# Two layers of a graph network: gathers on one engine instead of three queues, and sums moved from ScalarE to VectorE

## The chip, the cores and the metric

The kernel runs on one core of a Trainium2 chip. The metric is the time of one execution on the device, in microseconds. The core has five engines with instruction streams of their own: TensorE (PE), VectorE (DVE), ScalarE (ACT), GpSimd (POOL) and SyncE (SP). SP, ACT and POOL also issue DMA transfers. Engines wait for each other by semaphores.

## The reference

Four graph layers work on one node matrix `x` (6250 nodes, 128 columns) and one list of 200,000 edges, sorted by destination. Each layer takes `h = relu(layernorm(x))` and adds its result to `x`:

```python
# layer 1: mean of the neighbours' rows, then a linear map of [h, mean]
x = x + concat([h, segment_mean(h[src], dst)]) @ W.T + b
# layer 2: gated differences
theta = h[dst] - h[src]
w = sigmoid(relu(theta @ W1 + b1) @ W2 + b2)
x = x + segment_sum(w * theta, dst) + indeg * (h @ W4 + b4)
# layer 3: mean of relu(h @ Wp.T + bp) over neighbours, linear maps, elu, normed, residual
# layer 4: eight relations, one 128x128 weight each
all_h = einsum('ni,rio->rno', h, weight)
x = x + segment_sum(all_h[etypes, src] * norm, dst) + h @ loop_weight
```

The code counts layers from 0: its layers 1 and 3 are layers 2 and 4 here.

## The kernel before

**Tiles and groups.** 128 edges make a tile, four tiles a group (391 groups, the last with three tiles). A gather is an indirect DMA that brings the 128 source rows of one tile from a table in HBM into a slot of a ring in SBUF. In layer 2 the table `tab_hp` has 256 columns (a projected row for the hidden layer and `h` itself) and the ring has 7 slots of one group each. In layer 4 the table `tab_rel` has a row of 128 columns for each node and relation, and the ring has 10 slots.

**The order of the work.** One list, `plan`, is written by the host program, and each engine goes through it in order and does the entries that are its own. `plan_edges(layer)` writes a layer turn by turn. In a turn of layer 2 the tuple `steps` names the entries and how many groups each runs behind:

```python
steps = ((1, expand), (4, scatter), (2, hidden), (2, gates), (0, gather), (0, fetch_window), (3, onehot),
         (0, onehot_t))
```

For one group these are, in the order in which the data passes: `gather` (POOL, L1627) and `fetch_window` (SP, L1564 to L1568: the destinations of the group's edges, spread over all partitions, into one of three buffers, and a window of destination rows); `onehot_t` (DVE, L2177) compares destinations with the partition's node; `expand` (PE, L2876) multiplies by that one-hot and so brings the destination's rows; `hidden` (DVE, L2187 and L2192) subtracts the gathered rows, takes the relu and multiplies by the gate's weights; `gates` (ACT, L1878 four times with a running sum, then the sigmoid L1883); `onehot` (DVE, L2056, four times) makes one-hots weighted by the gate; `scatter` (PE, L2814) sums into the destination window in PSUM. When the last group of a window is done, ACT, PE and DVE add the window to an accumulator. A slot of the ring is free when its group's scatter is done. Node work of the next layers is spread over the turns.

Layer 4 gathers groups 94 to 390 in turns of `gather`, `onehot` and `scatter` (PE, L2811). PE multiplies dense packs of the first tiles in between (`plan_dense3`: DVE L2102 and L2103 make comparisons, PE L2748 counts, ACT L1843 copies, PE L2760 multiplies by `h`) until the packs are used up, some three quarters through the turns. Layers 1 and 3 make dense packs too and gather 99 groups each.

**Tiles fetched row by row.** `SINGLES` names groups whose last tile isn't gathered by POOL: in layer 2 each 13th group from group 14 by SP and each 33rd from group 39 by ACT; in layer 4 each 11th from the 14th by SP and each 33rd from the 42nd by ACT. For such a tile `single_rows` issues 128 DMAs of one row each, 12 a turn on SP (L1548) and 4 a turn on ACT (L1828), after loading the rows' offsets into registers (L1544 on SP). They fill one of two buffers for each queue. `single_copy` (L1555 on SP) waits for all 128 and for the group's slot, and copies the buffer into the slot. PE and, in layer 2, DVE wait for that copy too. The indices of these tiles are loaded by SP ahead of each of the two layers (40 and 33 DMAs) and turned into offsets by DVE (`single_offsets`).

## Time and profile before

| | us |
|---|---|
| Median of three runs (6467.77 to 6489.12) | 6469.66 |
| The profiled execution | 6471.23 |
| Its span, from the first to the last instruction | 6469.4 |
| PE busy in the span | 4106.0 (63%) |
| POOL busy | 3582.3 (55%) |
| DVE busy | 2974.1 (46%) |
| ACT busy | 1549.6 (24%) |

The shares are means over the whole span, which has stages of very different make. The granted TensorE clock was 0.784 of full speed on average. Instructions that issue DMAs or load registers aren't counted as busy, so SP has no row.

### The profile page before, as it was taken

To read this page: it belongs to the slowest core of one execution; us is meant where nothing else is said; L and a number is where in the kernel's file an instruction comes from. 1 tells how busy PE (TensorE), PEld (TensorE's weight loads), DVE (VectorE), ACT (ScalarE), POOL (GpSimd) and SP (SyncE) were. 2 spreads that over 40 slices of the span, in tenths; PEclk is the share of its full clock that TensorE was granted. 3 is DMA by queue.
4 is the path that set the end of the run, shared out by engine and by line. 5 is a ranking of instruction groups with operands and counts; after the bars stand their busy time and mean duration, and the time that the engine had idled before them with its cause. 6 is when DMAs were issued, how large, how long until landed. Compare 5 with 4: busy or idle time off the path is not lost.

```text
span 6469.4 us, 94542 instructions
## 1 busy us (share of the span) xinstructions
PE 4106.0 (63%) x22079; PEld 3091.6 (48%) x22089; DVE 2974.1 (46%) x9885; ACT 1549.6 (24%) x5718; POOL 3582.3 (55%) x3813
## 2 busy tenths in 40 slices
PE   4888994544455455455555487758788888886222
PEld 2444554544444444454545344425566666665222
DVE  7987764544444444444545533334444333332112
ACT  5554433222222222222322201122011111110000
POOL 4355535555555555555555466645666666665444
PEclk7899997666766667666667688879899999997556
DMA  3243434444444444444444455534111111111111
GB/s 104 88 133 121 146 117 140 128 126 121 127 126 126 121 125 125 124 122 120 124 122 130 129 168 167 174 119 168 43 45 44 44 43 45 44 45 41 33 48 38
DMA packets 333866, 671.58 MB, mean 104 GB/s; under 512 B 84472, under 2 KB 185404, under 8 KB 323836
## 3 DMA queue, kind: packets, MB, share of 16 engines
q0 software_dynamic: 151712, 361.28, 20.5%
q1 hardware_dynamic: 171980, 299.37, 14.1%
q10 hardware_dynamic: 9616, 4.86, 0.3%
q8 instruction: 183, 3.00, 0.2%
q14 instruction: 375, 3.07, 0.2%
HBM read 544.53 MB, written 113.38 MB: 102 GB/s over the span
## 4 chain that ended last, share of the span: by engine, by line
SPq 44%; issue 27%; PE 17%; DVE 6%; another core or an unknown queue 3%; ACT 2%; DMA 1%; DVEq 0%; ACTq 0%; POOL 0%
SPq L1548 33%; PE ps L2853 8%; SPq L1544 7%; PE ps L2838 3%; PE ps L2818 2%; SPq L1568 2%; PE ps L2697 1%; DVE tmp L2147 1%; SPq L1564 1%; DMA third<-dst_flat 1%; ACT h L1806 1%; DVE oneh L2062 0%; SPq L1565 0%; DVE turned_words L2148 0%
## 5 line engine op out<-in xcount | busy, mean ns | idle before, releaser
L1627 POOL DMA_INDIRECT rows<-tab_rel,third x1154 | 1145.7, 993 | 838.5 <-PE ps L2811 341.8
L1627 POOL DMA_INDIRECT rows<-tab_hp,idx_src x1092 | 1049.5, 961 | 809.0 <-PE ps L2814 404.5
L2876 PE MATMUL ps<-third 128*128 128x128 f32 x3126 | 657.9, 376 | 1128.7 <-issue 687.8
L1627 POOL DMA_INDIRECT rows<-tab_h,idx_src x790 | 776.9, 983 | 675.1 <-PE ps L2818 350.7
L2876 PEld LDWEIGHTS ps<-third 128*128 128x128 f32 x3126 | 568.3, 272 | 1209.4 <-issue 735.3
L1878 ACT ACTIVATE turned_words<-turned_words 128x128 f32<-128x128 f32 x1563 | 463.7, 298 | 1651.0 <-issue 842.4
L2853 PE MATMUL ps<-third,h 128*128 128x385 bf16 (+1 forms) x3626 | 777.7, 343 | 98.2 <-issue 72.2
L2177 DVE TENSOR_SCALAR third<-third,win_node 128x512 f32<-128x512 f32 x391 | 198.5, 508 | 1177.5 <-DMA third<-dst_flat 1133.0
L2811 PE MATMUL ps<-oneh,rows 128*128 128x128 f32 x2374 | 387.5, 315 | 471.5 <-DMA rows<-key 239.1
L2811 PEld LDWEIGHTS ps<-oneh,rows 128*128 128x128 f32 x2374 | 346.3, 223 | 531.0 <-issue 390.7
L1627 POOL DMA_INDIRECT third<-tab_hp,idx_src x432 | 414.2, 959 | 308.4 <-PE ps L2814 145.3
L2748 PE MATMUL ps<-third 128*128 128x408 f32 (+3 forms) x1368 | 528.1, 529 | 67.9 <-issue 30.5
L2853 PEld LDWEIGHTS ps<-third,h 128*128 128x128 bf16 x3626 | 356.9, 102 | 377.8 <-issue 150.6
L1806 ACT CAST h<-ps 128x504 f32 (+12 forms) x848 | 376.5, 476 | 417.3 <-PE ps L2838 364.1
L2814 PE MATMUL ps<-rows,oneh 128*128 128x129 f32 x2240 | 444.7, 363 | 16.1 <-issue 14.5
L2056 DVE TENSOR_SCALAR oneh<-iota_b,dst_rel,gate 128x128 f32<-128x128 f32 x1563 | 437.6, 353 | 17.0 <-issue 10.3
L2814 PEld LDWEIGHTS ps<-rows,oneh 128*128 128x128 f32 x2240 | 421.8, 279 | 15.4 <-issue 13.6
L2056 DVE TENSOR_SCALAR oneh<-iota_b,dst_rel,third 128x128 f32<-128x128 f32 x1187 | 326.1, 360 | 165.3 <-PE ps L2811 114.4
L2760 PE MATMUL ps<-acc,h 128*128 128x120 f32 (+3 forms) x2842 | 366.8, 285 | 51.8 <-issue 33.4
L2102 DVE TENSOR_SCALAR third<-iota_b,turned_words 128x128 f32<-128x128 f32 x260 | 82.7, 318 | 678.4 <-PE ps L2748 308.1
L2748 PEld LDWEIGHTS ps<-third 128*128 128x128 f32 x1368 | 261.0, 203 | 259.6 <-issue 148.3
L2760 PEld LDWEIGHTS ps<-acc,h 128*128 128x128 f32 x2842 | 348.8, 201 | 68.7 <-issue 41.7
(306 smaller groups left out, 5893.1 us busy)
## 6 DMA issues: line engine op xcount, KB each, us to landing
third<-dst_flat SPq DMA_DIRECT2D x390, 256.0 KB
third<-tab_hp SPq DMA_DIRECT2D x3712, 1.0 KB
cnt_d<-h SPq DMA_DIRECT2D x37, 1568.0 KB
h<-cnt_d SPq DMA_DIRECT2D x37, 1568.0 KB
key<-tab_rel SPq DMA_DIRECT2D x3200, 0.5 KB
tab_rel<-third SPq DMA_DIRECT2D x49, 512.0 KB
third<-tab_hp ACTq DMA_DIRECT2D x1408, 1.0 KB
rows<-tab_rel,third POOLq DMA_INDIRECT x1154
```

Source lines behind the costliest of these rows:

```text
L1544: _, begins = nc.values_load_multi_w_load_instructions(idx_single[layer][at:at + 1, r0:st["r1"]], engines=[sp.engine], min_val=0, max_val= ...
L1548: sp.dma_start(to[r0 + r:r0 + r + 1, :].bitcast(mybir.dt.uint8), flat[bass.ds(begin, size)].rearrange("(o b) -> o b", o=1)).then_inc(full. ...
L1627: pool.indirect_dma_start(out=to[:, t, 0:n], out_offset=None, in_=table[:, :], in_offset=bass.IndirectOffsetOnAxis(ap=idx[:, col:col + 1], ...
L1806: act.copy(counts[:, slot, q0:q1, bass.ds(off, w)], v).then_inc(s_cev.handle, 1)
L1878: last = act.activation(v, v, ACT.Copy, accum_out=zed[:, sl, t:t + 1])
L2056: last = dve.tensor_scalar(oneh[:, g % NONE_F, t, :], iota_b[:, :], dst_rel[:, col:col + 1], by, ALU.is_equal, ALU.mult)
L2748: last = pe.matmul(ps[bank][:, 0:(q1 - q0) * w], srow3[:, slot, :], pairs3[:, slot, q0 * w:q1 * w], start=st["start"], stop=st["stop"])
L2760: last = pe.matmul(ps[4][:, 0:width], h[:, q, :], weights3[:, q, 0:width], start=q == 0, stop=q == nb - 1)
L2811: last = pe.matmul(far3_banks[v % 3][:, 0:P], rows[:, slot, t, :], oneh[:, g % NONE_F, t, :], start=start, stop=stop)
L2814: last = pe.matmul(far_banks[v % 2][:, 0:P + 1], oneh[:, g % NONE_F, t, :], rows_hp[slot][:, t, P:2 * P + 1], start=start, stop=stop)
L2853: last = pe.matmul(ps[st["bank"]][0:width, 0:n_part], counts[:, u % 2, q, 0:width], h3[:, q, 0:n_part], start=q == 0, stop=q == nb - 1)
L2876: last = pe.matmul(ps_t[sl][:, t * P:(t + 1) * P], onehT[:, sl, t * P:(t + 1) * P], pwin[:, st["v"] % 2, :], start=True, stop=True)
```

## The change

No tile is fetched row by row any more: `SINGLES`, its buffers, semaphores, index loads, offsets and waits go, and POOL gathers all four tiles of each group in layers 2 and 4. The sums over the hidden columns, which ACT made by four activations with a running sum, are made by one reduction of DVE (`gate_sums`), which stands behind the one-hots of the group before and ahead of the next `onehot_t`; ACT keeps the sigmoid. In a turn's order `gather` and `fetch_window` now stand ahead of `gates`. The packs of dense tiles stay as they are.

```diff
-SINGLES = {1: (("sp", 14, 13, 12, 0), ("act", 39, 33, 4, 2)), 3: (("sp", 14, 11, 12, 0), ("act", 42, 33, 4, 4))}
...
-            singles, pace, single_of, single_full, n_moved = {}, {}, {}, {}, {}
-            for who, first, step, load, lead in SINGLES.get(layer, ()):
-                singles[who] = list(range(g0 + first, ng - 8, step))
-                pace[who] = load, lead
-                single_of.update((g, (who, j)) for j, g in enumerate(singles[who]))
-
-            def single_rows(g):
-                for who in singles:
-                    load, lead = pace[who]
-                    for j, at in enumerate(singles[who]):
-                        r0 = (g - (at - lead + (-P // load) - 1)) * load
-                        if 0 <= r0 < P:
-                            free = None
-                            if r0 == 0:
-                                assert s_rowoff.value
-                                single_full[who, j] = s_single[layer, who][j % 2].up(16 * P)
-                                free = n_moved[singles[who][j - 2]] if j > 1 else None
-                            plan.append(("single_rows", dict(layer=layer, who=who, j=j, r0=r0, r1=min(P, r0 + load), free=free,
-                                                             offsets=s_rowoff.value if r0 == 0 else 0)))
-                        if lead and g == at - lead:
-                            single_copy(at)
-
-            def single_copy(g):
-                who, j = single_of[g]
-                n_moved[g] = s_moved[layer, who][j % 2], s_moved[layer, who][j % 2].up(16)
-                plan.append(("single_copy", dict(layer=layer, who=who, j=j, slot=g % slots, t=tiles[g] - 1, free=slot_free.get(g % slots),
-                                                 full=single_full[who, j])))
 
             def gather(g):
                 if g in n_row:
                     return
                 sl = g % slots
-                n_row[g] = s_row[sl].up(16 * (tiles[g] - (g in single_of)))
-                plan.append(("gather", dict(layer=layer, g=g, slot=sl, free=slot_free.get(sl), n=tiles[g] - (g in single_of))))
-                if g in single_of and g not in n_moved:
-                    single_copy(g)
+                n_row[g] = s_row[sl].up(16 * tiles[g])
+                plan.append(("gather", dict(layer=layer, g=g, slot=sl, free=slot_free.get(sl))))
...
             def hidden(g):
                 n_hid[g] = s_hid.up()
-                plan.append(("hidden", dict(g=g, slot=g % slots, expand=n_expand[g], row=n_row[g], moved=n_moved.get(g), diff=s_diff.up(),
+                plan.append(("hidden", dict(g=g, slot=g % slots, expand=n_expand[g], row=n_row[g], diff=s_diff.up(),
                                             z=n_z.get(g - 2, 0))))
 
+            def gate_sums(g):
+                n_z[g] = s_z.up()
+                plan.append(("gate_sums", dict(g=g, hid=n_hid[g], gate=n_gate.get(g - 2, 0))))
+
             def gates(g):
-                n_z[g], n_gate[g] = s_z.up(), s_gate.up()
+                n_gate[g] = s_gate.up()
                 plan.append(("gates", dict(g=g, hid=n_hid[g], z=n_z[g], gate=n_gate.get(g - 2, 0), one=n_one.get(g - 2, 0))))
...
             if layer == 1:
-                steps = ((1, expand), (4, scatter), (2, hidden), (2, gates), (0, gather), (0, fetch_window), (3, onehot),
-                         (0, onehot_t))
+                steps = ((1, expand), (4, scatter), (2, hidden), (0, gather), (0, fetch_window), (3, onehot),
+                         (2, gate_sums), (2, gates), (0, onehot_t))
             else:
                 steps = ((0, gather), (0, onehot), (0 if layer == 3 else 1, scatter))
...
-                if layer in SINGLES:
-                    single_rows(g0 + turn)
-                    if turn == 1:
-                        plan.append(("single_offsets", dict(layer=layer, at=s_rowoff.up())))
...
-                    with nc.allow_non_contiguous_dma(reason="one index of each partition"):
-                        for k, g in enumerate(single_groups[3]):
-                            t = g * TPG + TPG - 1
-                            sp.dma_start(idx_single[3][k:k + 1, :].bitcast(U32), parked[0][:, t:t + 1].rearrange("p o -> o p")
-                                         ).then_inc(s_rowidx.handle, 16)
                     sp.dma_start(idx_rel, parked[0][:, :]).then_inc(s_late.handle, 16)
...
-                    sp.wait_ge(s_pair.handle, s_pair.value)
-                    sp.wait_ge(s_pack.handle, st["pack"])
-                    for k, g in enumerate(single_groups[1]):
-                        t = g * TPG + TPG - 1
-                        sp.dma_start(idx_single[1][k:k + 1, :], ins["src"][t * P:(t + 1) * P].rearrange("(o e) -> o e", o=1)
-                                     ).then_inc(s_rowidx.handle, 16)
...
-                elif kind == "single_rows" and st["who"] == "sp":
-                    layer, j, r0 = st["layer"], st["j"], st["r0"]
-                    table, full = tables[layer][0], s_single[layer, st["who"]][j % 2]
-                    to = single_at[layer, st["who"]][j % 2]
-                    if st["free"]:
-                        sp.wait_ge(st["free"][0].handle, st["free"][1])
-                    at = row_at_single[layer, st["who"]] + j
-                    if st["offsets"]:
-                        sp.wait_ge(s_rowoff.handle, st["offsets"])
-                    size = 4 * table.shape[1]
-                    flat = table.bitcast(mybir.dt.uint8).rearrange("r b -> (r b)")
-                    _, begins = nc.values_load_multi_w_load_instructions(
-                        idx_single[layer][at:at + 1, r0:st["r1"]], engines=[sp.engine], min_val=0, max_val=(table.shape[0] - 1) * size,
-                        skip_runtime_bounds_check_because="a row's number times its size, with numbers as the gathers use them")
-                    for r, begin in enumerate(begins):
-                        sp.dma_start(to[r0 + r:r0 + r + 1, :].bitcast(mybir.dt.uint8),
-                                     flat[bass.ds(begin, size)].rearrange("(o b) -> o b", o=1)).then_inc(full.handle, 16)
-                elif kind == "single_copy" and st["who"] == "sp":
-                    layer, j, sl = st["layer"], st["j"], st["slot"]
-                    sp.wait_ge(s_single[layer, st["who"]][j % 2].handle, st["full"])
-                    if st["free"]:
-                        sp.wait_ge(st["free"][0].handle, st["free"][1])
-                    sp.dma_start((rows_hp if layer == 1 else rows_at)[sl][:, st["t"], 0:tables[layer][0].shape[1]],
-                                 single_at[layer, st["who"]][j % 2]).then_inc(s_moved[layer, st["who"]][j % 2].handle, 16)
...
-                    for t in range(st["n"]):
+                    for t in range(tiles[g]):
...
-                    if st["layer"] in SINGLES:
-                        for k in range(3):
-                            if st["tab"][k]:
-                                act.wait_ge(s_tab[k].handle, st["tab"][k])
...
-                elif kind == "single_rows" and st["who"] == "act":
...
-                    act.wait_ge(s_hid.handle, st["hid"])
-                    if st["gate"]:
-                        act.wait_ge(s_gate.handle, st["gate"])
-                    for t in range(m):
-                        v = hid[:, sl, t * P:(t + 1) * P]
-                        last = act.activation(v, v, ACT.Copy, accum_out=zed[:, sl, t:t + 1])
-                    last.then_inc(s_z.handle, 1)
...
-                elif kind == "single_offsets":
-                    layer = st["layer"]
-                    n = len(single_groups[layer])
-                    dve.wait_ge(s_rowidx.handle, 16 * sum(len(single_groups[k]) for k in SINGLES if k <= layer))
-                    shift = (4 * tables[layer][0].shape[1]).bit_length() - 1
-                    assert 4 * tables[layer][0].shape[1] == 1 << shift
-                    v = idx_single[layer][0:n, :].bitcast(U32)
-                    dve.tensor_scalar(v, v, shift, None, ALU.logical_shift_left).then_inc(s_rowoff.handle, 1)
...
+                elif kind == "gate_sums":
+                    m, sl = tiles[st["g"]], st["g"] % 2
+                    dve.wait_ge(s_hid.handle, st["hid"])
+                    if st["gate"]:
+                        dve.wait_ge(s_gate.handle, st["gate"])
+                    dve.tensor_reduce(out=zed[:, sl, 0:m], in_=hid[:, sl, 0:m * P].rearrange("p (t f) -> p t f", f=P), axis=AXX, op=ALU.add
+                                      ).then_inc(s_z.handle, 1)
...
-                    if st["moved"]:
-                        dve.wait_ge(st["moved"][0].handle, st["moved"][1])
```

## Rows read from the trace of the kernel before

**Rows 1.** The page's chain that ended last, by line
```profile
SPq L1548 33%; PE ps L2853 8%; SPq L1544 7%; PE ps L2838 3%; PE ps L2818 2%; SPq L1568 2%; PE ps L2697 1%; DVE tmp L2147 1%; SPq L1564 1%; DMA third<-dst_flat 1%; ACT h L1806 1%; DVE oneh L2062 0%; SPq L1565 0%; DVE turned_words L2148 0%
```

**Rows 2.** Busy time by stage (us): layer 2, layer 3, layer 4 dense, layer 4 rest
```profile
1017.00:3597.00 2580.00, 1319.54 (x6925) 1227.35 (x6925) 1207.07 (x3064) 696.29 (x3671) 1463.70 (x1524) 0.69 0.43 124
3597.00:4476.00 879.00, 622.85 (x3105) 356.13 (x3103) 345.15 (x1467) 157.76 (x426) 490.82 (x513) 0.83 0.49 162
4476.00:5913.00 1437.00, 1186.43 (x6548) 888.12 (x6548) 511.28 (x1513) 194.70 (x487) 883.91 (x878) 0.91 0.17 44
5913.00:6469.00 556.00, 157.58 (x836) 145.78 (x834) 108.30 (x372) 7.30 (x13) 261.73 (x276) 0.61 0.16 41
```

**Rows 3.** Waits of SP's queue, 1400 to 3400 us: total, times, longest
```profile
SPq L1555 <- DMA third<-tab_hp: 4.6, 9, 1.0
```

**Rows 4.** Timeline inside layer 2: start, us, engine, line
```profile
2000.62 4.39 SPq L1548 DMA_DIRECT2D third<-tab_hp  x12
...
2004.10 0.94 POOL L1627 DMA_INDIRECT rows<-tab_hp,idx_src  x1 [0.30 <-issue]
...
2005.03 0.00 SPq L1568 DMA_DIRECT2D third<-dst_flat  x1
...
2006.07 4.41 SPq L1548 DMA_DIRECT2D third<-tab_hp  x12
...
2008.26 0.49 DVE L2177 TENSOR_SCALAR third<-third,win_node 128x512 f32<-128x512 f32 x1 [2.92 <-DMA third<-dst_flat]
```

**Rows 5.** Groups by line in layer 2, 1100 to 3500 us
```profile
L1627 POOL DMA_INDIRECT rows<-tab_hp,idx_src x1013 | 973.3, 961 | 747.1 <-PE ps L2814 374.6 <-issue 263.7 <-remote 108.8
...
L2056 DVE TENSOR_SCALAR oneh<-iota_b,dst_rel,gate 128x128 f32<-128x128 f32 x1460 | 408.9, 353 | 14.3 <-issue 9.9 <-ACT gate L1883 4.4
L2192 DVE SCALAR_TENSOR_TENSOR turned_words<-ps,w 128x512 f32<-128x512 f32 x365 | 252.4, 692 | 12.5
L2177 DVE TENSOR_SCALAR third<-third,win_node 128x512 f32<-128x512 f32 x364 | 185.4, 509 | 1101.9 <-DMA third<-dst_flat 1057.7 <-issue 44.0
L2187 DVE TENSOR_TENSOR ps<-ps,rows 128x512 f32<-128x512 f32 x261 | 180.4, 691 | 78.8 <-remote 71.1 <-PE ps L2876 5.2 <-issue 2.4
...
L1878 ACT ACTIVATE turned_words<-turned_words 128x128 f32<-128x128 f32 x1460 | 433.2, 298 | 1550.0 <-issue 820.1 <-DVE turned_words L2192 726.8 <-PE ps L2814 3.1
...
L1883 ACT ACTIVATE gate<-zed,b 128x4 f32<-128x4 f32 x364 | 108.3, 298 | 21.7 <-remote 8.9 <-ACT turned_words L1878 1.5
```

**Rows 6.** Timeline: layer 2's first gather, and its last
```profile
1017.00 0.97 POOL L1627 DMA_INDIRECT rows<-tab_hp,idx_src  x1 [3.99 <-DVEq L2209]
...
3593.22 0.94 POOL L1627 DMA_INDIRECT third<-tab_hp,idx_src  x1 [0.30 <-issue]
```

**Rows 7.** Groups by line: the reductions that DVE makes elsewhere
```profile
L2427 DVE TENSOR_REDUCE n_inside<-acc 128x1 f32<-128x2732 f32 x1 | 3.0, 2999 | 0.0
...
L2365 DVE TENSOR_REDUCE acc<-acc 128x1 f32<-128x69 f32 (+18 forms) x19 | 1.8, 177 | 0.0
```

**Rows 8.** PE's groups: three of layer 4's dense part, then the rest's first
```profile
L2748 PE MATMUL ps<-third 128*128 128x408 f32 (+3 forms) x1368 | 528.1, 529 | 67.9 <-issue 30.5 <-ACT acc L1843 29.4 <-DVE third L2103 7.8
L2760 PE MATMUL ps<-acc,h 128*128 128x120 f32 (+3 forms) x2842 | 366.8, 285 | 51.8 <-issue 33.4 <-ACT acc L1843 17.8
L2811 PE MATMUL ps<-oneh,rows 128*128 128x128 f32 x1736 | 261.9, 296 | 102.8 <-issue 55.6 <-DVE oneh L2056 33.9 <-DMA rows<-key 11.9
...
L2811 PE MATMUL ps<-oneh,rows 128*128 128x128 f32 x638 | 125.6, 367 | 368.7 <-DMA rows<-key 227.2 <-DVE oneh L2056 79.3 <-issue 62.0
```

**Rows 9.** POOL's groups: layer 4's dense part, then the rest
```profile
L1627 POOL DMA_INDIRECT rows<-tab_rel,third x878 | 884.0, 1007 | 563.8 <-issue 224.4 <-PE ps L2811 185.5 <-remote 125.9
...
L1627 POOL DMA_INDIRECT rows<-tab_rel,third x276 | 261.7, 948 | 274.7 <-PE ps L2811 156.3 <-issue 77.8 <-remote 40.6
```

**Rows 10.** Timeline: the last gather of the kernel
```profile
6444.84 0.94 POOL L1627 DMA_INDIRECT rows<-tab_rel,third  x1 [0.30 <-issue]
```

**Rows 11.** Timeline of SP ahead of layer 4
```profile
4253.06 22.06 SPq L1481 DMA_DIRECT2D key<-parked_rel  x33
```

More of the change, by code:

```diff
@@ L919, in scatter @@
                 plan.append(("scatter", dict(layer=layer, g=g, v=v, slot=g % slots, sums=sums, one=n_one[g], row=n_row[g],
-                                             first=first, last=last, add=n_gadd.get(v - banks, added_before if layer == 3 else 0),
-                                             moved=n_moved.get(g))))
+                                             first=first, last=last, add=n_gadd.get(v - banks, added_before if layer == 3 else 0))))
                 if last:
@@ L1411, in general_tensor @@
                     last.then_inc(q["scat"], 1)
-        single_groups, row_at_single = {}, {}
-        for layer in SINGLES:
-            single_groups[layer] = []
-            for who, first, step, *_ in SINGLES[layer]:
-                row_at_single[layer, who] = len(single_groups[layer])
-                single_groups[layer] += range((0, 0, 0, HEAD_END)[layer] + first, ng - 8, step)
         def sync_program(sp):
```

44 lines of the change are left out of this document (2 added, 42 removed).

## The prediction

> **What bounds the kernel now.** I read the page's chain of waits first, then a table of busy time by stage, then who waits for whom in each stage, and last the instructions of a few turns in order of time. The chain is to be read for the engine that holds it: a third of the whole span lies on one line of SP's queue, L1548, which fetches single rows, and 7% on L1544, which loads the rows' numbers into registers [rows 1]. These two lines exist only in layers 2 and 4, so they hold far more than a third of those. The table by stage says that no compute engine is full in layer 2: of 2580 us PE is busy 1320, DVE 1207, POOL 1464 [rows 2]. A stage in which nothing is full is either paced by a queue or by a ring of waits, and the waits tell which: in 2000 us of layer 2 SP's longest wait comes to 4.6 us in total [rows 3]. SP never waits, so it is SP for whom the others wait. The timeline shows how: 12 rows take SP 4.39 us, then comes the fetch of the next destination numbers (L1568), then register loads and the next 12 rows, which begin 5.45 us after the first 12; DVE sits idle 2.92 us until that fetch lands [rows 4]. Over the stage DVE is idle 1102 us ahead of L2177, 1058 of them for that fetch [rows 5]. L2177 runs 364 times in 2400 us, so a group of four tiles takes 6.59 us [rows 5].
>
> POOL would go faster. One gather takes 0.961 us and the next starts 0.30 us after it when nothing is awaited [rows 4, 5]: 1.26 us, 5.04 us for four. It waits because the slots come free late (375 us for PE's scatter, and much of the rest) [rows 5].
>
> Layer 4 has two parts. In the dense part PE is busy 1186 of 1437 us: it is PE's [rows 2], and the awaited row copies cost PE 11.9 us only [rows 8]. In the rest, 556 us with PE busy 158, PE waits 227 us for the copies of fetched rows [rows 2, 8]: SP again.
>
> **What is taken away, layer 2.** All row fetches of SP and ACT, their register loads and index loads go, and SP keeps one fetch a group. POOL then makes 1563 gathers where it made 1524 [rows 2], the 39 others included. What bounds it next: POOL at 1.26 us a gather gives 1563 x 1.26 = 1969 us. PE's 1320 us and DVE's 1207 us plus what it gains lie below that. I add 40 us, 2%, for waits that the seven slots don't hide, an estimate of mine (bounds: nothing, and the rival below). 2009 us against the 2576 from the first gather to the last now [rows 6]: **567 us less**. Without any stretch of a gather (0.94 + 0.30 us each, rows 4) it would be 1938, and 638 less.
>
> DMA is no bound on the way: its share is 0.43 at 6.59 us a group, so 0.43 x 6.59 / 5.04 = 0.56, and layer 3 runs at 0.49 with more bytes a second [rows 2].
>
> **The gates' sums.** ACT loses four activations of 0.298 us a group and keeps the sigmoid of 0.298 [rows 5]; ACT was idle most of the time, so this gives nothing by itself. DVE gains one reduction of 128x512 a group. The trace has none of this size; two others, 128x2732 in 2.999 us and narrow ones (up to 69 columns) in 0.177 [rows 7], bound it from both sides, and the line through them gives 0.177 + 443 x 2.822 / 2663 = 0.65 us. DVE's group is now 4 x 0.353 + 0.692 + 0.509 + 0.691 = 3.30 us [rows 5], then 3.95; all of DVE's layer-2 work is 1207 + 391 x 0.65 = 1461 us, under POOL's 1969. So it costs nothing, covered by POOL's gathers; if that cover were gone it would cost up to 254 us. In DVE's order the reduction stands behind the one-hots of the group before, and behind it is queued the comparison L2177 for the newest group, which PE needs in the next turn: it comes 0.65 us later in a turn of 5.04. The sigmoid waits for the reduction, and the one-hots that need the sigmoid come a turn later.
>
> **A rule that speaks against it.** Gathers meet DVE now: a gather takes 0.948 us in the rest of layer 4, 0.961 in layer 2 and 1.007 in the dense part, where DVE works on wide tiles [rows 5, 9]. The Trainium skill (SBUF — State Buffer, Who interferes with whom) says that DVE's `tensor_scalar` in a two-port mode and descriptor writing by GpSimd shut each other out for a whole instruction, and that a DMA issued elsewhere escapes this, while `tensor_reduce` never contends on this chip. The trace agrees in kind, with 13 to 59 ns a gather. Moving tiles to POOL exposes 72 more gathers to it; at 59 ns that is 4 us. The full lock is a rival below.
>
> **Layer 4, the dense part.** POOL at 4 x (1.007 + 0.30) = 5.23 us a group is below PE's present pace, and PE stays the bound [rows 2, 9]. PE's idle time ahead of its three main lines is 223 us [rows 8]. The 11.9 for copied rows go. Of the 47 behind ACT's copies I take half, since ACT's row fetches stand in its queue ahead of those copies. Of the 119.5 with no named cause and the 33.9 for one-hots I take a third, 51. Sum 12 + 24 + 51 = 87, I take **85 us** (bounds 12 and 223).
>
> **Layer 4, the rest.** 276 gathers are left when the dense part ends [rows 9], and about 8 fetched tiles join them (one group in 11 by SP, one in 33 by ACT): 284 x (0.948 + 0.30) = 354 us. From the last gather's start to the end it is 24.6 us now and stays [rows 10]. 379 us against 556: **177 us less**.
>
> **Between.** The 33 index loads of SP ahead of layer 4 (22 us) go [rows 11]. I cost this at nothing: they run while the last nodes of layer 3 are still being made, and if SP was in fact the late one there the gain is up to their 22 us. Layer 2's own index loads lie under POOL's first gathers, which don't wait for them.
>
> **Sum.** 567 + 85 + 177 = 829 us. The profiled execution took 6471.2 us for a span of 6469.4, 1.6 above the median of 6469.66. 6471 - 829 = 5642; I say **5640**.
>
> **The rivals.**
> *A ring of waits, not POOL, becomes the pace of layer 2.* A group passes L2177, PE's expansion, two DVE operations, the reduction, the sigmoid, the one-hots, the scatter. If handshakes of this ring add 1.85 us to DVE's 3.95, a group takes 5.8 us: 2268 us, 308 less. With the rest as above 6471 - 308 - 85 - 177 = 5900. For it: PE and ACT show much idle time with no named cause. Against it: the steps are spread over five turns, and seven slots leave POOL far ahead.
> *POOL is already the pace, slower.* If POOL's idle time were part of a gather's cost that the profile doesn't show as busy, 72 more gathers would cost 72 x 1.26 = 91 us: 6560. It decides when POOL's true pitch in layer 2 reaches 6.59 / 4 = 1.65 us. Against it: 747 us of idle time in 1013 gathers, half of it with PE as the releaser [rows 5].
> *The lock in full, slower.* If every `TENSOR_SCALAR` of layer 2 held up a gather for its whole length, a group would take 5.04 + 0.51 + 4 x 0.353 = 6.96 us, 2721 in all, 145 more than now. With the one-hots alone (1.41 us) in layer 4, its dense part would take 217 groups (878 gathers and 25 fetched tiles are 226 groups, less the 10 that POOL is ahead) x (5.23 + 1.41) = 1441 us, 4 more, and the rest 71 x (4.99 + 1.41) + 25 = 479, 77 less: 6471 + 145 + 4 - 77 = 6543. It decides from 1.55 us of hold-up a group; the rows show 4 x 13 ns.
> *The change does nothing on the path*, because SP only fills time that something else sets: 6470. Against it: the 1058 us of DVE and 227 us of PE that end on SP's transfers.
>
> **How the numbers follow.** POOL's pace 0.76 (own range 5510 to 5750); the ring 0.16; POOL already the pace 0.03; the lock 0.02; nothing 0.03, half of it within 0.3%, which is about what a measurement of this kernel can tell from no change (20 us). The range takes in the ring: 5500 to 5900. Below lie no stalls and no stretch in layer 2 together with most of PE's idle time. Faster 0.94, same 0.015, slower 0.045.
>
> **What would show it.** In the changed profile POOL's gathers in layer 2 should follow each other at 1.25 to 1.3 us with hardly a wait for PE's scatter, and L2177's successor should run every 5.0 to 5.2 us. DVE should be busy some 0.7 of layer 2, the reduction near 0.65 us. SP should wait for DVE. In layer 4 PE's busy share in the dense part should rise to about 0.87, and the rest should have no gap over 10 us. I am wrong if POOL still waits for PE more than 1 us a group in layer 2, or if the dense part doesn't shorten while the rest does.

## The result and the profile after

The changed kernel takes 5994.5 us (median of 10 runs, 5972.3 to 6007.0) beside 6482.4 for the kernel before (median of 10): a ratio of 0.9247, 95% interval [0.9225, 0.927]. It is 488 us faster where I forecast 829, and 5994.5 lies above the whole range. The profiled execution has a span of 5975.5 us, 494 less than before.

By stage (layer 2, layer 3, layer 4 dense, layer 4 rest; the columns are the times, PE, PEld, DVE, ACT and POOL busy with their instructions, PE's granted clock, DMA share, GB/s), to be set beside [rows 2]:

```profile
1018.00:3303.00 2285.00, 1220.29 (x6899) 1127.53 (x6900) 1409.85 (x3445) 198.97 (x566) 1513.75 (x1562) 0.73 0.49 137
3303.00:4177.00 874.00, 622.84 (x3130) 355.85 (x3128) 351.31 (x1476) 153.72 (x402) 490.38 (x514) 0.85 0.49 164
4177.00:5540.00 1363.00, 1166.47 (x6485) 875.91 (x6486) 511.88 (x1512) 194.10 (x485) 903.26 (x898) 0.93 0.17 44
5540.00:5975.00 435.00, 171.16 (x899) 158.60 (x898) 107.45 (x372) 7.74 (x15) 273.72 (x290) 0.64 0.20 51
```

Layer 2 gave 291 us (2576 to 2285 from the first gather to the last), layer 3 gave 5, the dense part 74, the rest 121: 491 in all. The forecast was 567, 0, 85 and 177. So the shortfall is 276 us in layer 2 and 56 in the rest of layer 4; both are stages whose forecast was a number of gathers times 1.25 to 1.26 us.

The chain that ended last, by line (answers to [rows 1]):

```profile
PE ps L2725 9%; DVE oneh L1925 7%; PE ps L2622 6%; PE ps L2634 5%; PE ps L2683 4%; DVE ps L2061 3%; PE ps L2710 3%; DVE zed L2053 3%; PE ps L2748 3%; DVE third L2046 2%; PE ps L2690 2%; PE ps L2571 1%; PE ps L2686 1%; DVE tmp L2016 1%
```

SP's longest wait, 1400 to 3400 us (total, times, longest; answers to [rows 3]):

```profile
SPq L1480 <- DVE third L2046: 746.7, 111, 15.8
```

SP has all but left the chain, and it waits for DVE now. POOL doesn't stand in the chain at all: it goes through PE and DVE in small pieces. Keep that in mind for what follows. The groups of layer 2, 1100 to 3200 us (L1539 is the gather, L2061 and L2066 the hidden step, L2053 the new sums, L2046 the comparison for the expansion; answers to [rows 5, 7]):

```profile
L1539 POOL DMA_INDIRECT rows<-tab_hp,idx_src x1028 | 998.4, 971 | 516.3 <-issue 281.7 <-remote 214.4 <-PE ps L2686 20.2
...
L1539 POOL DMA_INDIRECT third<-tab_hp,idx_src x408 | 394.4, 967 | 192.0 <-issue 114.2 <-remote 67.7 <-PE ps L2686 10.1
...
L2053 DVE TENSOR_REDUCE zed<-turned_words 128x4 f32<-128x512 f32 x360 | 244.8, 680 | 0.0
L2061 DVE TENSOR_TENSOR ps<-ps,rows 128x512 f32<-128x512 f32 x256 | 178.3, 696 | 465.5 <-remote 371.8 <-PE ps L2748 49.1 <-issue 44.5
L2046 DVE TENSOR_SCALAR third<-third,win_node 128x512 f32<-128x512 f32 x360 | 174.6, 485 | 0.6 <-DMA third<-dst_flat 0.6
...
L2061 DVE TENSOR_TENSOR ps<-ps,third 128x512 f32<-128x512 f32 x104 | 72.4, 696 | 188.2 <-remote 150.5 <-PE ps L2748 23.2 <-issue 14.4
```

The gathers of layer 4's rest, 5540 to 5975 us (answers to [rows 9]):

```profile
L1539 POOL DMA_INDIRECT rows<-tab_rel,third x290 | 274.6, 947 | 141.9 <-issue 84.3 <-remote 38.1 <-PE ps L2683 19.5
```

In layer 2 1436 gathers in 2100 us are 1.462 us each, 5.85 us a group. DVE no longer waits for SP's fetch (0.6 us ahead of L2046), but 465.5 + 188.2 us ahead of L2061, mostly for a releaser that the profile can't place. One such wait, in order of time (start, us, engine, line, and in brackets the idle time ahead of it):

```profile
2093.96 1.16 PE L2748 MATMUL ps<-third 128*128 128x128 f32 x8 [0.55 <-issue]
...
2094.95 1.06 PE L2686 MATMUL ps<-rows,oneh 128*128 128x129 f32 x8
...
2097.30 1.16 PE L2748 MATMUL ps<-third 128*128 128x128 f32 x8 [1.29 <-issue]
...
2101.43 0.95 POOL L1539 DMA_INDIRECT rows<-tab_hp,idx_src  x1 [0.30 <-issue]
2104.69 0.70 DVE L2061 TENSOR_TENSOR ps<-ps,rows 128x512 f32<-128x512 f32 x1 [7.44 <-remote]
2105.01 0.94 POOL L1539 DMA_INDIRECT rows<-tab_hp,idx_src  x1 [2.64 <-remote]
```

DVE waits for an expansion, the first L2748 shown. Its products are over at 2095.1 in the record, yet DVE goes on at 2104.69. POOL waits for the scatter L2686 shown, which frees a slot; it is over at 2096.0, and POOL goes on at 2105.01. The semaphore records have these two signals at 2104.66 and 2104.76, and that of the second expansion, over at 2098.5, at 2104.85: a bunch, 0.7 us after the rows of POOL's last gather have landed (2104.0). It looks like a ring of waits, my rival A, and 5.85 us a group is its 5.8 almost to the digit. The experiments leave such a ring a part of the loss at most.

### The profile page after: what moved, and what is told of

Read it like the earlier page. It is cut to its first block, busy times and chain, and to the rows that moved or that the text cites. A ratio compares the mean times of both kernels' runs of the same rounds, so it can differ in the third digit from the quotient of the medians.

```text
span 5975.5 us, 71688 instructions
## 1 busy us (share of the span) xinstructions
PE 3991.8 (67%) x22079; PEld 2988.0 (50%) x22089; DVE 3182.1 (53%) x10274; ACT 1047.6 (18%) x2592; POOL 3662.2 (61%) x3885
## 4 chain that ended last, share of the span: by engine, by line
PE 37%; DVE 23%; another core or an unknown queue 19%; issue 16%; ACT 2%; DVEq 1%; SPq 1%; DMA 0%; ACTq 0%; POOL 0%
PE ps L2725 9%; DVE oneh L1925 7%; PE ps L2622 6%; PE ps L2634 5%; PE ps L2683 4%; DVE ps L2061 3%; PE ps L2710 3%; DVE zed L2053 3%; PE ps L2748 3%; DVE third L2046 2%; PE ps L2690 2%; PE ps L2571 1%; PE ps L2686 1%; DVE tmp L2016 1%
## 5 line engine op out<-in xcount | busy, mean ns | idle before, releaser
L1539 POOL DMA_INDIRECT rows<-tab_rel,third x1187 | 1177.3, 992 | 616.6 <-issue 326.0
L1539 POOL DMA_INDIRECT rows<-tab_hp,idx_src x1120 | 1086.9, 970 | 565.5 <-issue 306.8
L1539 POOL DMA_INDIRECT rows<-tab_h,idx_src x790 | 774.7, 981 | 679.6 <-PE ps L2690 350.8
L2748 PE MATMUL ps<-third 128*128 128x128 f32 x3126 | 612.2, 357 | 693.9 <-DVE third L2046 396.1
L2748 PEld LDWEIGHTS ps<-third 128*128 128x128 f32 x3126 | 540.9, 260 | 754.0 <-DVE third L2046 424.3
L1539 POOL DMA_INDIRECT third<-tab_hp,idx_src x443 | 427.8, 966 | 209.5 <-issue 123.6
L2686 PE MATMUL ps<-rows,oneh 128*128 128x129 f32 x2240 | 415.1, 333 | 86.8 <-issue 83.5
L2061 DVE TENSOR_TENSOR ps<-ps,rows 128x512 f32<-128x512 f32 x280 | 194.9, 696 | 509.5 <-remote 396.7
L2686 PEld LDWEIGHTS ps<-rows,oneh 128*128 128x128 f32 x2240 | 378.7, 248 | 97.4 <-issue 94.9
L2634 PE MATMUL ps<-acc,h 128*128 128x120 f32 (+3 forms) x2842 | 380.3, 289 | 69.0 <-issue 45.0
L1760 ACT ACTIVATE gate<-zed,b 128x4 f32<-128x4 f32 x391 | 116.3, 297 | 1701.1 <-DVE zed L2053 797.8
L2622 PEld LDWEIGHTS ps<-third 128*128 128x128 f32 x1368 | 261.0, 202 | 238.8 <-issue 144.5
```

The lines of the kernel that those rows point to most:

```text
L1539: pool.indirect_dma_start(out=to[:, t, 0:n], out_offset=None, in_=table[:, :], in_offset=bass.IndirectOffsetOnAxis(ap=idx[:, col:col + 1], ...
L2061: dve.tensor_tensor(out=v, in0=v, in1=rows_hp[st["slot"]][:, 0:m, 0:P], op=ALU.subtract).then_inc(s_diff.handle, 1)
L2622: last = pe.matmul(ps[bank][:, 0:(q1 - q0) * w], srow3[:, slot, :], pairs3[:, slot, q0 * w:q1 * w], start=st["start"], stop=st["stop"])
L2634: last = pe.matmul(ps[4][:, 0:width], h[:, q, :], weights3[:, q, 0:width], start=q == 0, stop=q == nb - 1)
L2686: last = pe.matmul(far_banks[v % 2][:, 0:P + 1], oneh[:, g % NONE_F, t, :], rows_hp[slot][:, t, P:2 * P + 1], start=start, stop=stop)
L2748: last = pe.matmul(ps_t[sl][:, t * P:(t + 1) * P], onehT[:, sl, t * P:(t + 1) * P], pwin[:, st["v"] % 2, :], start=True, stop=True)
```

## The experiments

Layer 2's pace is given as gathers in a stretch of the profile divided into its length. Times are medians. The edits are shown shortened; code beside them that stays is left out.

**A deeper ring of slots, and a third buffer between DVE and PE.**

```
-HP_SLOT = 7
+HP_SLOT = 10
```

> The changed kernel with a ring of 10 row slots in layer 2 instead of 7, nothing else. In the changed kernel a group of layer 2 takes 5.85 us where I forecast POOL's own 5.04. Theory A (the ring of slots sets the pace: a slot comes back 41 us after its gather, over 7 slots): ten slots leave POOL at its own 5.0 to 5.1 us a group, layer 2 falls by some 290 to 315 us, the kernel to about 5690. Theory B (VectorE and TensorE go round a ring of two buffers, one-hot and expanded rows, and POOL only waits because of it): the rows merely lie longer in their slots, layer 2 stays at 5.8 to 5.9 us a group, the kernel at 5990 within 20. Theory C (TensorE is simply full in layer 2, its work takes longer than the records say): as B, no change.

Second kernel, besides:

```
-ps_t = ps[0:2];  onehT: s=2
+ps_t = ps[0:3];  onehT: s=3
-steps = ((1, expand), (4, scatter), (2, hidden), ... (3, onehot), (2, gate_sums), (2, gates), ...
+steps = ((1, expand), (5, scatter), (3, hidden), ... (4, onehot), (3, gate_sums), (3, gates), ...
```

> The changed kernel with ten row slots as in the run beside it, and besides a third buffer in the ring of VectorE and TensorE: one-hots of three groups, a third PSUM bank for the expanded rows, and the steps that read them (hidden, sums, gates, one-hot, scatter) each one turn later. Theory A: as with ten slots alone, about 5690, nothing more from the third buffer. Theory B: two turns now hold 3.35 us of VectorE and about 8.35 us from the one-hot to the expanded rows (2 x 5.85 less 3.35); with three turns to hold them the ring would go at 3.9 us, so POOL's 5.04 us bounds, some 315 us less, about 5680. Theory C: TensorE is as full as before, 5990 within 30.

6006 us (0.9266 [0.9239, 0.9293]) and 5997 us (0.9249 [0.9221, 0.9276]): no change, 1.463 and 1.459 us a gather. Theories A and B fall.

**Less work on the ring.** The sums go back to ScalarE in one kernel; in the other the scatter multiplies two tiles of four.

```
-    (2, gate_sums), (2, gates), (0, onehot_t))
+    (2, gates), (0, onehot_t))      # with ACT's four accumulating copies of the kernel before
```

> The changed kernel with the gates' sums of layer 2 given back to ScalarE, four accumulating copies a group as in the kernel before; all gathers stay on POOL. Theory A (slots): the ring of 7 loses one turn's 0.68 us of VectorE in 41, 0.1 us a group, 5955. Theory B (two buffers): a turn of VectorE is 0.65 us shorter and two groups share one, so 0.33 us a group less, 390 groups, about 128 us, 5865. Theory C (TensorE full): no change, 5990. Theory D (VectorE's turn is all of it): 0.65 us a group, 254 us, 5740.

```
 elif kind == "scatter":
+    m = (m + 1) // 2 if st["layer"] == 1 else m
```

> The changed kernel whose scatter of layer 2 multiplies only two of a group's four tiles into the sums, so half of that matrix product is left out; everything else is issued and waited for as before. A group's four products are recorded with about 1.2 us, so 0.6 us a group of TensorE is gone. Theory A: at most a seventh of it, 0.1 us a group, 5955. Theory B: at most half of it, 0.3 us a group, where a scatter stands between the one-hot and the expanded rows, 5875 to 5990. Theory C (TensorE full): all of it or more, since the work then takes longer than recorded, 0.6 us a group or over, 5750 or less.

6016 us (0.9279 [0.925, 0.9309]) and 5991 us (0.9235 [0.9205, 0.9265]): 1.467 and 1.451 us a gather. D falls, and so does C. The sums on DVE cost nothing on the path, as forecast.

**The same bytes without an index.** Plain transfers of 128 consecutive rows in place of each gather of layer 2 (so the rows are the wrong ones), issued by SP, then by POOL.

```
-pool.indirect_dma_start(out=to[:, t, 0:n], in_=table[:, :], in_offset=...)
+sp.dma_start(rows_hp[slot][:, t, 0:2 * P], table[r0:r0 + P, 0:2 * P])     # second kernel: pool.dma_start
```

> The changed kernel whose rows of layer 2 are fetched by SP with plain transfers of 128 consecutive table rows, four a group, same bytes in the same packets of 1 KB, into the same seven slots: the gather by index is left out, so the rows are the wrong ones; POOL issues nothing in layer 2. Theories A to D have fallen in the four runs before. Theory E: while POOL issues gathers one after another, TensorE's signals to the other engines are held back and come in a bunch some 2.3 us after POOL's last gather ends; without POOL's gathers they come at once, VectorE's own 3.6 us a group (1410 us busy in 391 groups) up to 4.4 bound layer 2, it takes 1410 to 1720 us instead of 2285, the kernel 5120 to 5430. Theory F: TensorE's signals are late by something of TensorE's own, and POOL stops only as a consequence: 5.85 us a group as before, 5990. Theory G: the bytes that move delay them, whoever issues: 5990 too.

> As the run beside it, the same plain transfers of consecutive rows instead of gathers by index in layer 2, but issued by POOL. Theory E: POOL's issuing itself holds TensorE's signals, and reading an index is not needed for it: POOL stops every few groups, the signals come in bunches 2 to 3 us later, a group takes its four issues (about 1.26 us each if a plain one costs POOL what a gather costs, 5.04) and a share of the stop, 5.8 us, the kernel about 5990. If instead only the gather by index does it, POOL's issues go on without stops, 5.04 us a group or less, 5680 or less. Theories F and G: 5990, with the bunches in the run beside it too.

5122 us (0.7917 [0.7894, 0.794]) and 5128 us (0.7915 [0.7892, 0.7937]). The stretch from 1100 to 2300 us with POOL issuing (columns as above):

```profile
1100.00:2300.00 1200.00, 773.90 (x5859) 713.30 (x5860) 1184.18 (x2939) 161.33 (x474) 712.01 (x1336) 0.96 0.72 223
```

POOL's transfers in it, as a group:

```profile
L1541 POOL DMA_DIRECT2D rows<-tab_hp x956 | 509.4, 540 | 347.0 <-PE ps L2690 321.3 <-issue 25.5
```

DVE is full (1184 of 1200 us), 1336 tiles are 334 groups, 3.59 us each. So the ring of DVE and PE, with its two buffers and seven slots, can go at 3.59 us where its signals come at once; its own work isn't the limit at 5.85. The waits of DVE and POOL on an unplaced releaser are gone. F and G fall too: the same bytes from the same queue do no harm, only gathers by index do.

**Everything deeper.** Four PSUM banks of expanded rows, four of their one-hots, six one-hots of the scatter, eight slots.

```
-ps_t = ps[0:2];  onehT: s=2;  oneh[:, g % NONE_F];  HP_SLOT = 7
+ps_t = ps[0:4];  onehT: s=4;  oneh_at[g % 6];       HP_SLOT = 8
-(4, scatter), (2, hidden), (3, onehot)
+(6, scatter), (4, hidden), (5, onehot)
```

> The changed kernel with everything that waits for TensorE's signals in layer 2 made deeper: four PSUM banks of expanded rows instead of two, four slots of their one-hots instead of two, six one-hots of the scatter instead of three, eight row slots instead of seven, the steps that read them two turns later. Theory E: the three groups that go between two of POOL's stops (12 gathers, three one-hots of the scatter) become four or more, so a stop of 2.5 us falls on four groups: (4 x 5.04 + 2.5) / 4 = 5.67 us a group, some 70 us less, 5925, and 5680 if no stop is left. Theory F: the lateness grows with the depth or stays, 5.85 us a group, 5990.

5988 us (0.9247 [0.9225, 0.927]), 1.458 us a gather. Theory E's number fell as well: POOL still stops, for 2.45 us on average after 12 gathers (82 of its 119 runs between two stops in 1100 to 3200 us) and for 3.24 us after 16. That is 0.2 us for each gather since the last stop and looks like a price not shown as busy time, hence theory H; but after runs of 8 or 4 the stop is 2.0 us as well, so it isn't in proportion throughout.

**No work of PE, then no one-hots, then nothing beside the gathers.** Layer 2 without expansion and scatter, a slot coming free by DVE's hidden step; then without DVE's comparisons; then with the gathers alone.

```
 def scatter(g):
+    if layer == 1: return
 def expand(g):
+    if g > 1: return
 def hidden(g):
+    slot_free[g % slots] = (s_hid, n_hid[g])
```

> The changed kernel whose layer 2 leaves out TensorE's part of the group loop: no expansion after the first two groups, no scatter, no far sums; a slot comes free by VectorE's own step (hidden), so POOL waits for VectorE alone. All 1563 gathers by index stay. Theory E (gathers by index hold back TensorE's signals): nothing waits for TensorE any more, POOL goes at its recorded 1.26 us a gather, 5.04 us a group, layer 2 takes some 1970 us instead of 2285 and the kernel about 5680, less some 20 to 40 for the work left out at its ends. Theory H, new since the deeper buffers changed nothing: a gather by index really takes POOL 1.463 us when they follow each other without end (the mean over any 48 gathers of layer 2 is 1.41 to 1.47 us in the changed kernel and in the one with everything deeper), the stops are where the missing 0.2 us a gather shows, and TensorE's waits are only their shadow: 1563 x 1.463 = 2287 us, layer 2 as before, the kernel 5960 to 6000.

```
 def onehot(g):
+    if layer == 1: return
 def onehot_t(g):
+    if g > 1: return
```

> As the run without TensorE's part of layer 2 (there 1563 gathers took 2225 us from the first to the last, 1.423 us each, the kernel 5941), and VectorE's one-hots are left out too: the four comparisons of the scatter and the wide one for the expansion, 1.9 us of VectorE's 3.95 a group; its two hidden steps and the sums stay, and SP's fetch of the destination numbers. Theory H (1.42 to 1.46 us is what a gather by index costs POOL in a long run, whoever works beside it): 2200 to 2240 us for the gathers, the kernel 5900 to 5950. Theory S (VectorE's comparisons hold up the gathers' descriptors, which the recorded length of a gather doesn't show): the gathers go at their recorded 1.26 us, 1970 us, the kernel 5690. The Trainium skill (SBUF — State Buffer, Who interferes with whom) says that tensor_scalar in a two-port mode locks GpSimd out of writing descriptors; by it theory S would hold.

```
 def hidden(g):
+    slot_free[g % slots] = (s_row[g % slots], n_row[g])
+    if g > 1: return
 def gate_sums(g), gates(g):
+    if g > 1: return
```

> As the run beside it, and all of the group loop's work is left out but for its first two groups: in layer 2 POOL gathers 1563 tiles into seven slots and waits only for the rows of the gather seven groups back to have landed; SP fetches each group's destination numbers, nobody reads them. The nodes' own work runs beside it as before. Theory H: still 1.42 to 1.46 us a gather, 2200 to 2280 us, the kernel 5880 to 5960, and the stops are then waits for landed rows. Theory S, or any contention with the compute engines: 1.25 us a gather, 1955 us, the kernel about 5650.

5941 us (0.9201 [0.9171, 0.9232]), 5880 us (0.9089 [0.9062, 0.9116]) and 5873 us (0.9078 [0.9053, 0.9103]). The gathers alone, as groups from 1100 to 3100 us:

```profile
L1560 POOL DMA_INDIRECT rows<-tab_hp,idx_src x1034 | 1106.9, 1070 | 334.1 <-issue 334.1
L1560 POOL DMA_INDIRECT third<-tab_hp,idx_src x408 | 428.2, 1050 | 131.4 <-issue 131.4
```

The same in order of time, around the 174th gather (at 1240.54 us) and late in the layer:

```profile
1238.00 0.94 POOL L1560 DMA_INDIRECT rows<-tab_hp,idx_src  x1 [0.30 <-issue]
1239.25 0.95 POOL L1560 DMA_INDIRECT rows<-tab_hp,idx_src  x1 [0.30 <-issue]
1240.54 1.26 POOL L1560 DMA_INDIRECT rows<-tab_hp,idx_src  x1 [0.34 <-issue]
1242.10 1.11 POOL L1560 DMA_INDIRECT rows<-tab_hp,idx_src  x1 [0.30 <-issue]
...
3000.00 1.10 POOL L1560 DMA_INDIRECT rows<-tab_hp,idx_src  x1 [0.30 <-issue]
3001.40 1.10 POOL L1560 DMA_INDIRECT rows<-tab_hp,idx_src  x1 [0.30 <-issue]
3002.80 1.10 POOL L1560 DMA_INDIRECT rows<-tab_hp,idx_src  x1 [0.30 <-issue]
```

This settles that 1.26 us can't be had. POOL waits for nothing here, beside it run only SP's fetches and some of the nodes' own work (from 2400 to 3100 us PE, DVE and ACT do nothing at all), and a gather still takes 1.387 us (1442 in 2000 us). It isn't so from the start: the first 173 gathers follow each other at 1.253 us without a stop, and then the recorded length grows: from start to start it is 1.35 to 1.45 us over each 40 gathers, and from 2400 us on 1.40, each gather recorded with 1.10. So a run has to be far longer than those of the kernel before to show the price. The rows aren't what piles up meanwhile: they land 2.3 to 4.9 us after their gather starts, before the change of pace and behind it. What does pile up, no run shows.

The changed kernel, though, stops as soon as its first 28 gathers have filled the slots: gathers 41 to 80 take 1.47 us each and 81 to 120 take 1.43, with recorded lengths of 0.95 to 0.96 us. So its stops don't wait for that change of pace, and that they are the same price in another form is argued and not shown. What is shown is a floor: with everything else left out the gathers take 2160 us. From the first gather to the last, with parts left out in this order:

| layer 2 | us | per gather |
|---|---|---|
| forecast from short runs, 1563 x 1.26 | 1969 | 1.26 |
| gathers alone | 2160 | 1.383 |
| with DVE's hidden steps and sums | 2167 | 1.388 |
| with DVE's one-hots | 2225 | 1.424 |
| with PE's part: the changed kernel | 2285 | 1.463 |

Theory S falls: leaving the comparisons out gives 58 us, not 255. H was nearest in all three and too high each time: it named 5960 to 6000, 5900 to 5950 and 5880 to 5960 us, and in the last stops for landed rows, where no gap between two gathers is over 0.9 us. In the kernel without PE's part the stops are there still, and it is DVE that waits for an unplaced releaser, ahead of the second hidden operation (L2074), which waits for DVE's own first one and the sums (waits, 1100 to 3200 us):

```profile
DVE turned_words L2074 <- remote: 577.1, 114, 9.2
...
POOL rows L1547 <- DVE turned_words L2074: 164.0, 59, 6.7
```

**What the price is one of.** The gathers alone, with 64 rows instead of 128; then with 128 rows of 256 B instead of 1 KB (other rows).

```
-out=to[:, t, 0:n], in_=table[:, :], in_offset=...(ap=idx[:, col:col + 1])
+out=to[0:64, t, 0:n], in_=table[:, :], in_offset=...(ap=idx[0:64, col:col + 1])
```

> As the run with the gathers alone (1.40 us each from start to start, without a stop), but a gather of layer 2 fetches 64 rows instead of 128; 1563 gathers as before. If the price is one of rows: 0.70 us each or what issuing takes at least, the gathers 1100 to 1300 us, the kernel 4800 to 5000. If it is one of instructions: 1.40 us, 2160 us, 5870.

```
+out=to[:, t, 0:64], in_=table.rearrange("r (c w) -> (r c) w", w=64)
```

> As the run with the gathers alone, with 128 rows of 256 B instead of 1 KB (so other rows than the reference's). If the bytes set the price: less than 1.25 us each, the gathers under 1950 us. If the number of rows does: 1.40 us, 2160 us, the kernel 5870.

One run each, beside a kernel before that took 6381 us there, so the pace counts and not the time (1100 to 3100 us; 64 rows, then 256 B):

```profile
L1561 POOL DMA_INDIRECT rows<-tab_hp,idx_src x1024 | 1098.1, 1072 | 322.0 <-issue 322.0
L1561 POOL DMA_INDIRECT third<-tab_hp,idx_src x416 | 452.3, 1087 | 129.3 <-issue 129.3
```

```profile
L1562 POOL DMA_INDIRECT rows<-tab_hp,idx_src x1030 | 1109.9, 1078 | 317.8 <-issue 317.8
L1562 POOL DMA_INDIRECT third<-tab_hp,idx_src x412 | 441.3, 1071 | 131.5 <-issue 131.5
```

1440 and 1442 gathers in 2000 us, as with 128 rows of 1 KB. In this range the price goes by the instruction, neither by rows nor by bytes. The step to 1.40 us comes again, at the 138th gather with 64 rows (1.208 us each until then) and at the 174th with 256 B (1.25). In all three runs POOL is then 25 to 26 us ahead of a pace of 1.40 us (173 x 1.40 - 216.8 = 25.4; 26.2 in the others): it looks as if something that is emptied at one gather in 1.40 us had filled up, which is an inference from these three numbers. The Trainium skill (DMA: Bandwidth & Descriptors, Latency and other measured facts) gives a software-issued DMA about 1 us to its first byte, for the emission by GpSimd. The time recorded on POOL, 0.95 to 1.10 us, is near that, but the first packet of a gather behind a stop starts 1.66 us after the gather (median of 41 stops of over 2.6 us in the changed kernel's layer 2), later than the page has it.

**Fewer gathers.** The kernel before with the sums on DVE and thinner fetching row by row, each tile so fetched being one gather less. (Each entry: queue, first group, groups between, rows a turn, lead; 1 is layer 2, 3 is layer 4.)

```
+SINGLES = {1: (("sp", 17, 13, 10, 0), ("act", 42, 39, 4, 2)), 3: (("sp", 17, 13, 10, 0),)}
```

> The kernel before with the gates' sums on VectorE as in the changed one, and with row by row fetching kept, but thinner: in layer 2 SP fetches 29 tiles (one every 13 groups, 10 rows a turn instead of 12) and ScalarE 9, in layer 4 SP 21 tiles and ScalarE none. So POOL has 59 gathers fewer than in the changed kernel. Theory H: each is worth 1.463 us, 86 us less than the changed kernel's 5990, about 5905, as long as SP's ten rows (10 x 0.37 us, with the loads of their numbers and the fetch of a group some 4.7 us) stay inside a group's 5.85 us. Theory E: POOL's stops set the pace and not the number of gathers, 5.85 us a group, 5990. Rival: SP's queue is late again for VectorE, as in the kernel before: over 6000.

```
+SINGLES = {1: (("sp", 26, 22, 6, 0), ("act", 42, 33, 4, 2)), 3: (("sp", 26, 22, 6, 0),)}
```

> The kernel before with the gates' sums on VectorE and thin fetching row by row: in layer 2 SP fetches 17 tiles (one every 22 groups, six rows a turn) and ScalarE 11, in layer 4 SP 13. With ten rows a turn SP was late again: VectorE waited 915 us in 2100 for its fetch of the destination numbers, and layer 2 took 6.7 us a group. Theory H: 41 gathers less at 1.46 us, 60 us less than the changed kernel's 5990, some 5930, if SP's turn (six rows at 0.33 us, their numbers' loads, one fetch: 4 us) stays under 5.85 us. If SP's turn with its loads of numbers is over that, or its fetches come late behind the rows: over 6000.

6485 us (1.0034 [1.0017, 1.0051]) and 6063 us (0.9375 [0.9355, 0.9396]). In the first SP is late again (wait in 1100 to 3200 us):

```profile
DVE third L2174 <- DMA third<-dst_flat: 914.7, 289, 9.5
```

With six rows a turn that wait is 533 us. Both rivals came true: SP's turn with the loads of the rows' numbers is longer than I had put it (7.1 us instead of 4.7 from one block of ten rows to the next, five turns from 2002.9 us on).

With ScalarE alone:

```
+SINGLES = {1: (("act", 29, 22, 6, 2),), 3: (("act", 42, 33, 4, 4),)}
```

> The kernel before with the gates' sums on VectorE and row by row fetching by ScalarE alone, thin: 17 tiles in layer 2 (one every 22 groups, six rows a turn), 8 in layer 4 as before; SP fetches none. With six rows a turn on SP the fetch of the destination numbers was late for VectorE by 533 us in 2100 and the kernel took 6063. Theory H (a gather costs 1.46 us in layer 2): 25 gathers less, 36 us, 5955 against the changed kernel's 5990; SP is free for its fetches. If ScalarE's rows delay the gates or its copies by more than that: 5990 to 6050.

5937 us, but the kernel before took 6381 beside it (0.9296 [0.9272, 0.9321]). So it ran once more beside the changed kernel, with a denser version, `{1: (("act", 23, 16, 8, 2),), 3: (("act", 31, 22, 6, 4),)}`:

> The changed kernel once more, beside the two versions with thin fetching by ScalarE, since the kernel before took 6381 us in the run with the first of these and 6470 to 6485 in the others, so that ratios to it don't compare the two. Every theory: 5940 to 6000, by what this chip gives the gathers.

> The version with ScalarE alone fetching rows again (17 tiles in layer 2, 8 in layer 4, the gates' sums on VectorE), on one chip with the changed kernel. Theory H: 25 gathers less at 1.46 us, 36 us under the changed kernel, 0.6%; its profile had layer 2 at 2271 us instead of 2285 and the rest of layer 4 at 418 instead of 435. Rival: the row fetches cost elsewhere what they save, within 15 us of the changed kernel.

> The same with more tiles: in layer 2 one every 16 groups, eight rows a turn (23 tiles), in layer 4 one every 22 groups, six rows a turn (12). Theory H: 35 gathers less, 51 us under the changed kernel, 0.85%. Rival: ScalarE's eight rows stand ahead of the gates and delay them, the gain shrinks or turns into a loss of some tens of us.

5992 us (0.9253 [0.9209, 0.9297]), 5998 us (0.9261 [0.9218, 0.9305]) and 6027 us (0.9312 [0.9269, 0.9356]). No gain: in layer 2 the gathers that are left take 1.484 and 1.495 us each in place of 1.460. H's count, so much less for each gather less, came true in none of these versions. A group takes 5.87 and 5.89 us beside 5.84 in the changed kernel, which is also what theory E said of fewer gathers. Whether ScalarE's fetches cost what they save or the stops go by groups, these runs don't tell. Nothing tried that does the whole work beats the changed kernel.

## Why the prediction was wrong

Its direction and the places of the gain were right. One term was mis-sized, and with it most of the miss is told.

- **SP as the bound before: right.** Without the row fetches SP waits 747 us for DVE, and every stage that it held has shortened.
- **"POOL at 1.26 us a gather gives 1563 x 1.26 = 1969 us": the step that failed.** The 0.961 + 0.30 us was read off short runs [rows 4, 5]; of 252 runs between two stops of over 1 us (1100 to 3200 us of the kernel before) 187 had three or four gathers and one more than eight. With nothing else on the core a gather costs 1.38 us (2160 us in all), beside the group's work 1.46. So 191 of the 276 us missed (2160 less 1969) stay missed whatever else is left out.
- **"40 us for waits": too small.** It is 125 us (2285 less 2160), of which DVE's one-hots make 58 and PE's part 60, left out in that order. How they make it stays open: late signals or a price of the gathers that grows beside other work.
- **Rival A, the ring of waits: its number came, its mechanism didn't.** It gave 5900 with 5.8 us a group, by handshakes that add 1.85 us to DVE's work. DVE does wait for late signals, but without the whole ring the gathers still take 2160 us, so it owns 125 us of layer 2 at most; the ring goes at 3.59 us with plain transfers, and no deeper buffer moved it. That its 5.8 us a group came is luck, as far as the runs show.
- **The rival "POOL is already the pace": its doubt was right, its size not.** It asked whether a gather could cost more than the profile shows as busy. It does in a long run, but 1.38 us alone and 1.46 beside the rest, not the 1.65 from which the change would have lost.
- **The gates' sums: right.** 0.680 us measured, 0.65 estimated, and without them the kernel is no faster.
- **The rule on DVE and GpSimd: under-sized.** I took 4 us; the comparisons, 1.9 us a group, make 58. The Trainium skill (SBUF — State Buffer, Who interferes with whom) lets DVE's `tensor_scalar` in a two-port mode shut out descriptor writing. That it is this lock isn't shown: the recorded length of a gather doesn't fall without the comparisons (0.972 us with them, 1.048 without), and PE's part costs as much. The full lock of my rival is far off (its dense part has a slip: 226 groups less 10 are 216, so 6536 and not 6543).
- **Layer 4, the dense part: right.** 74 us against 85, PE busy 0.856 against 0.87. POOL goes at 1363 / 898 = 1.52 us a gather there, so PE need not be its only bound; this wasn't tried apart.
- **Layer 4, the rest: the same term again.** 290 gathers from 5540 us to the last at 5954.4 are 1.43 us each, not 1.248: (1.43 - 1.248) x 290 = 53 of the 56 us missed. A gather is recorded with 0.947 us here, and the difference is stops for slots (19.5 us for PE, 38.1 unplaced). These gathers weren't run alone, so whether their floor is higher than 1.25 us isn't shown.
- **Between, and the index loads: right**, 5 us in layer 3.

With 1.40 us, known only now, in place of 1.26 the same sum gives 2188 + 40 in layer 2, a gain of 348, and 284 x 1.40 + 25 = 423 in the rest, a gain of 133: 6471 - 348 - 85 - 133 = 5905. Of what is then still missing 2285 - 2228 = 57 us are layer 2's waits.

My own test, PE awaited for over 1 us a group in layer 2, was blind to this: POOL's waits on PE and the unplaced releaser come to (214.4 + 67.7 + 20.2 + 10.1) / 359 = 0.87 us. The sign that showed it was the pitch, 1.46 us where I had named 1.25 to 1.3.

## What to carry to other kernels

A price read off short runs of an instruction isn't its price in a long one: before multiplying it by 1500, look how long the runs are from which it comes, and give it a range if they are short. Here mostly runs of three or four stood behind 1.26 us, and the dearer pace began after 137 to 173 gathers; only a run of the instruction alone, as many times as the sum counts it, showed it. When deeper buffers leave the pace where it was, that run also tells how much the waits can own at most. A cheap second test is to swap the suspected instruction for a plain one of the same bytes.

## What was unexpected

- A gather by index costs POOL 1.38 us in a long run with nothing beside it, alike for 128 rows of 1 KB, 64 rows, and 128 rows of 256 B: 1.21 to 1.25 us for the first 137 to 173, then 1.40. A plain transfer issued by POOL is recorded with 0.54 us.
- While gathers follow each other, signals of PE and DVE reach their waiters late (7.44 us in the turn shown; DVE waits 522 us in 2100 for unplaced releasers at L2061), and with plain transfers this is gone. What delays them wasn't found: the runs show that it goes with gathers by index, that in the turn shown they come in a bunch once POOL has stopped, and that making room for it buys nothing.
- The granted clock of layer 2 was 0.73 of full speed with gathers and 0.96 with plain transfers, where PE was busy 0.64 of the time instead of 0.53.
